# Turning tiles in the tail of a graph and feed-forward kernel: TensorE turns replaced by transposing DMA transfers

**Profile.** One profiled execution on the slowest core, in us unless ns is written; L12 is line 12 of the kernel. 1 busy time (PEld: TensorE's weight loads), 2 busy tenths in 40 slices (PEclk: granted clock), 3 DMA queues, 4 the chain that ended last, 5 costly groups with the idle time before them and its releaser, 6 DMA issues.

```text
span 1271.1 us, 18190 instructions
## 1 busy us (share of the span) xinstructions
PE 1193.1 (94%) x7204; PEld 636.9 (50%) x7204; DVE 670.8 (53%) x1342; ACT 427.2 (34%) x547; POOL 148.2 (12%) x235
## 2 busy tenths in 40 slices
PE   3899999995999999997999999999999999999993
PEld 2455554553666666673444555555444444444441
DVE  7888885876555555566652432231344343444343
ACT  4355455543544444453453113222212011111110
POOL 3000000243000000004331000000000121112100
PEclk9999999997999999999899999999999999999996
DMA  9600013255987777666542112411122200011001
GB/s 365 273 31 30 22 35 131 82 228 206 319 292 235 241 237 237 208 218 207 197 137 74 52 34 68 132 67 37 63 100 84 100 1 34 34 51 50 34 17 46
DMA packets 53227, 159.05 MB, mean 125 GB/s; under 512 B 6122, under 2 KB 6506, under 8 KB 53136
## 3 DMA queue, kind: packets, MB, share of 16 engines
q1 hardware_dynamic: 35760, 94.17, 21.3%
q0 software_dynamic: 9024, 33.56, 7.6%
q10 hardware_dynamic: 8352, 30.09, 6.9%
HBM read 109.68 MB, written 48.11 MB: 124 GB/s over the span
## 4 chain that ended last, share of the span: by engine, by line
PE 68%; DMA 2%; DVE 2%; ACT 1%; issue 1%; POOL 1%; ACTq 0%; DVEq 0%; SPq 0%; POOLq 0%
PE ps_t L1852 8%; PE ps_e L1349 8%; PE ps_t L1882 8%; PE ps_t L1834 8%; PE ps_t L1807 8%; PE ps_e L1334 8%; PE ps_t L1901 7%; PE ps_t L1844 7%; PE ps_t L1921 3%; PE ps_e L1317 2%; PE ps_t L1930 2%; DMA BIG<-results,slot_i 1%; DMA results<-BIG 1%; PE ps_t L1794 1%; PE ps_t L1891 0%
## 5 line engine op out<-in xcount | busy, mean ns | idle before, releaser
L1349 PE MATMUL ps_e<-BIG 128*128 128x512 f16 (+1 forms) x576 | 128.1, 379 | 0.0
L587 PE MATMUL ps_l<-BIG 128*128 128x512 f16 x480 | 113.6, 387 | 6.2 <-DVE BIG L741 3.9
L1382 DVE SCALAR_TENSOR_TENSOR BIG<-BIG 128x1024 f16<-128x1024 f32 x68 | 82.3, 1224 | 64.1 <-ACT BIG L1203 63.4
L1807 PE MATMUL ps_t<-BIG 128*128 128x512 f16 x480 | 108.1, 386 | 6.9 <-ACT BIG L1700 6.9
L1334 PE MATMUL ps_e<-BIG 128*128 128x336 f16 (+2 forms) x864 | 111.3, 290 | 1.5 <-ACT BIG L1208 1.0
L1882 PE MATMUL ps_t<-BIG,X 128*128 128x512 f16 x480 | 105.2, 379 | 0.0
L1852 PE MATMUL ps_t<-BIG,X 128*128 128x512 f16 x480 | 103.9, 379 | 0.0
L1834 PE MATMUL ps_t<-BIG 128*128 128x512 f16 (+2 forms) x576 | 103.0, 340 | 0.0
L1334 PEld LDWEIGHTS ps_e<-BIG 128*128 128x128 f16 x864 | 79.7, 98 | 33.0 <-ACT BIG L1208 1.2
L633 PE MATMUL ps_l<-BIG 128*128 128x512 f16 x400 | 88.4, 379 | 0.9 <-DVE BIG L914 0.9
L1349 PEld LDWEIGHTS ps_e<-BIG 128*128 128x128 f16 (+1 forms) x576 | 58.9, 104 | 59.1
(11 more groups left out here) (246 smaller groups left out, 1551.0 us busy)
## 6 DMA issues: line engine op xcount, KB each, us to landing
BIG<-w SPq DMA_DIRECT2D x60, 512.0 KB, 4.5
xs<-BIG SPq DMA_DIRECT2D x3, 3584.0 KB, 31.2
X<-x SPq DMA_DIRECT2D x18, 512.0 KB, 8.3
results<-BIG ACTq DMA_DIRECT2D x16, 512.0 KB, 5.1
stage_t<-s SPq DMA_DIRECT2D x32, 256.0 KB, 3.5
g_row<-xs ACTq DMA_DIRECT2D x14, 512.0 KB, 4.7
rows<-BIG SPq DMA_DIRECT2D x10, 512.0 KB, 2.8
xres<-X ACTq DMA_DIRECT2D x10, 512.0 KB, 3.8
```

The costliest lines, as they stand in the source:

```text
L587: mm = pe.matmul(h_ps[:, h, :], xT[:, j % 2, a, k, :], w[:, k, b, h * HALF:(h + 1) * HALF], start=bool(first and (j or i % 3 == 0)), stop= ...
L1349: mm = pe.matmul(y_ps(m)[:, h * HALF:(h + 1) * HALF], hT[:, a, k, at:at + n], w2s[:, k, b, h * HALF:(h + 1) * HALF], start=(k == 0 and a + ...
L1382: dve.scalar_tensor_tensor(lo_, src, WS, hi_, ALU.mult, ALU.subtract).then_inc(w_lo, 1)
L1807: mm = pe.matmul(ps[:, 4 + 2 * (j % 2) + h, :], XT[:, k, a, j * P:(j + 1) * P], halves[:, h, k, b, :], start=(k == 0 and a + b == 0), stop ...
```

**Old kernel.**

| | before |
|---|---|
| time, median of three runs (lowest, highest) | 1272.5 us (1272.08, 1273.69) |
| the profiled execution: its own time, its span | 1272.79 us, 1271.1 us |
| TensorE matmul busy | 1193.1 us (94%) |
| VectorE / ScalarE / GpSimd busy | 53% / 34% / 12% |
| mean granted TensorE clock | 0.979 |
| first loop of the tail | about 577 to 707 us |
| last loop of the tail | 998 us to the end |

**Computes.**

```python
x = x + L0_gnn(layernorm(x)); x = x + L0_ffn(layernorm(x))       # before the tail (its last merge is in the tail)
def sage(h, W_self, W_neigh, b):
    mean = segment_sum(h[src], dst) * deg_inv[:, None]
    return h @ W_self + mean @ W_neigh + b
n = layernorm(x)
x = x + sage(relu(sage(n, W_self0, W_neigh0, b0)), W_self1, W_neigh1, b1)
n = layernorm(x)                                                  # bitlinear: activations to whole numbers, weights to -1, 0, 1
x = x + bitlinear(silu(bitlinear(n, w_gate)) * bitlinear(n, w_up), w_down)
```

**Modification.** ScalarE issues a transposing DMA transfer (`dma_start_transpose`) in the three places: one of 128 x 2048 float16 for each merged tile (high and low part together), one of 128 x 1024 for the normalized whole numbers and one of 128 x 512 for the gated ones. The turns on TensorE and the copies of them by ScalarE are gone; the waits that stood on them stand on the transfers' semaphores. `XT` has its high/low index outermost now.

```diff
-                XT = BIG[:, 0:20480].rearrange("p (k a n) -> p k a n", k=KD, a=2)
+                XT = BIG[:, 0:20480].rearrange("p (a k n) -> p a k n", k=KD, a=2)
...
 # ScalarE, norm(j)
                         if j >= 2:
-                            act.wait_ge(turned, 2 * j - 2)
+                            act.wait_ge(x_turned[j % 2], 16 * (j // 2))
                         act.activation(n16[:, j % 2, 0, :], n32[:, j % 2, :], ACT.Copy).then_inc(hi_ok, 1)
-                    def put(j):
-                        for a, done in ((0, put_hi), (1, put_lo)):
-                            act.wait_ge(turned, 2 * j + 1 + a)
-                            act.activation(XT[:, :, a, j * P:(j + 1) * P], ps[:, 2 * (j % 2) + a, :].bitcast(F16).rearrange("p (k n) -> p k n", k=KD),
-                                           ACT.Copy).then_inc(done, 1)
+                    def turn(j):
+                        act.wait_ge(lo_ok, j + 1)
+                        act.dma_start_transpose(XT[:, :, :, j * P:(j + 1) * P].rearrange("p a k n -> p (a k) n"),
+                                                n16[:, j % 2, :, :].rearrange("p a d -> p (a d)")).then_inc(x_turned[j % 2], 16)
...
                             for s in range(2):
                                 act.wait_ge(experts_.stored[s], 16 * 12)
-                            put(0)
+                            turn(0)
                         if j < NT:
                             norm(j)
                         if 2 <= j <= NT:
-                            put(j - 1)
+                            turn(j - 1)
...
 # ScalarE, last loop
-                            act.wait_ge(q_turned, i + 1)
+                            act.wait_ge(whole_ok, i + 1)
                             if i:
                                 act.wait_ge(up_ok, i)
-                            act.activation(qT[:, :, :], ps[:, 0, :].bitcast(F16).rearrange("p (k n) -> p k n", k=KD), ACT.Copy).then_inc(q_out, 1)
+                            act.dma_start_transpose(qT[:, :, :], whole[:, :]).then_inc(q_turned[i % 2], 16)
                         if n >= 2:
                             i = n - 2
-                            act.wait_ge(v_turned, i + 1)
+                            act.wait_ge(v_whole, i + 1)
                             if i >= 2:
                                 act.wait_ge(down_ok, i - 1)
-                            act.activation(gT[:, i % 2, :, :], ps[:, 0, 0:HALF // 2].bitcast(F16).rearrange("p (k n) -> p k n", k=4), ACT.Copy).then_inc(v_out, 1)
+                            act.dma_start_transpose(gT[:, i % 2, :, :], gq[:, i % 2, :]).then_inc(v_turned[i % 2], 16)
...
 # TensorE, first loop
                     def first(j, hs):
-                        pe.wait_ge(put_hi, j + 1)
-                        pe.wait_ge(put_lo, j + 1)
+                        pe.wait_ge(x_turned[j % 2], 16 * (j // 2 + 1))
...
-                    turn(0)
                     for j in range(NT):
-                        first(j, range(1))
-                        if 0 < j < NT - 1:
-                            turn(j + 1)
-                        first(j, range(1, 2)).then_inc(g0_ok, 1)
-                        if j == 0:
-                            turn(1)
+                        first(j, range(2)).then_inc(g0_ok, 1)
...
 # TensorE, last loop
-                            for k in range(KD):
-                                mm = pe.transpose(ps[:, 0, :].bitcast(F16)[:, k * P:(k + 1) * P], whole[:, k * P:(k + 1) * P], ident[:, :])
-                            mm.then_inc(q_turned, 1)
...
-                            for k in range(4):
-                                mm = pe.transpose(ps[:, 0, :].bitcast(F16)[:, k * P:(k + 1) * P], gq[:, i % 2, k * P:(k + 1) * P], ident[:, :])
-                            mm.then_inc(v_turned, 1)
...
-                            pe.wait_ge(q_out, i + 1)
+                            pe.wait_ge(q_turned[i % 2], 16 * (i // 2 + 1))
...
-                            pe.wait_ge(v_out, i + 1)
+                            pe.wait_ge(v_turned[i % 2], 16 * (i // 2 + 1))
```

More of the change, by code:

```diff
@@ L1530, in tail @@
                 xres = nc.dram_tensor("xres", (NP, D), F32, kind="Internal").ap()
-                names = "ones_ok row_ok row_out row_chain c0_in c0_ok degree_ok added stats moments root n32_ok hi_ok lo_ok turned put_hi put_lo"
-                (ones_ok, row_ok, row_out, row_chain, c0_in, c0_ok, degree_ok, added, stats, moments, root, n32_ok, hi_ok, lo_ok, turned,
-                 put_hi, put_lo) = (sem(f"t_{n}") for n in names.split())
+                names = "ones_ok row_ok row_out row_chain c0_in c0_ok degree_ok added stats moments root n32_ok hi_ok lo_ok"
+                (ones_ok, row_ok, row_out, row_chain, c0_in, c0_ok, degree_ok, added, stats, moments, root, n32_ok, hi_ok, lo_ok) = (sem(f"t_{n}") for n in names.split())
                 names = "w_hi w_lo g0_ok g0_hi g0_lo self_ok u_ok agg_ok t_ok v_ok hh_ok hl_ok g1_ok g1_hi g1_lo"
@@ L1540, in tail @@
                  rounded, whole_ok) = (sem(f"t_{n}") for n in names.split())
-                names = "q_turned q_out k_ok up_ok gate_free v_first v_chain v_whole v_turned v_out down_ok x_ok"
-                q_turned, q_out, k_ok, up_ok, gate_free, v_first, v_chain, v_whole, v_turned, v_out, down_ok, x_ok = (
+                names = "k_ok up_ok gate_free v_first v_chain v_whole down_ok x_ok"
+                k_ok, up_ok, gate_free, v_first, v_chain, v_whole, down_ok, x_ok = (
                     sem(f"t_{n}") for n in names.split())
@@ L1545, in tail @@
                 t_in = [sem(f"t_in{r}") for r in range(2)]
+                x_turned, q_turned, v_turned = ([sem(f"t_{n}{r}") for r in range(2)] for n in "x_turned q_turned v_turned".split())
                 def bank1(u):
@@ L1626, in _ @@
                     pool.wait_ge(lo_ok, NT)
-                    pool.wait_ge(turned, 2 * NT)
+                    for r in range(2):
+                        pool.wait_ge(x_turned[r], 16 * NT // 2)
                     def magnitudes(i):
@@ L1769, in _ @@
                             act.activation(n32[:, i % 2, :], XR[:, i % 4, :], ACT.Identity, bias=shift[:, i:i + 1], scale=rstd[:, i:i + 1]).then_inc(m32_ok, 1)
-                            act.wait_ge(q_turned, i + 1)
+                            act.wait_ge(whole_ok, i + 1)
                             if i:
                                 act.wait_ge(up_ok, i)
-                            act.activation(qT[:, :, :], ps[:, 0, :].bitcast(F16).rearrange("p (k n) -> p k n", k=KD), ACT.Copy).then_inc(q_out, 1)
+                            act.dma_start_transpose(qT[:, :, :], whole[:, :]).then_inc(q_turned[i % 2], 16)
                         if n >= 2:
                             i = n - 2
-                            act.wait_ge(v_turned, i + 1)
+                            act.wait_ge(v_whole, i + 1)
                             if i >= 2:
                                 act.wait_ge(down_ok, i - 1)
-                            act.activation(gT[:, i % 2, :, :], ps[:, 0, 0:HALF // 2].bitcast(F16).rearrange("p (k n) -> p k n", k=4), ACT.Copy).then_inc(v_out, 1)
+                            act.dma_start_transpose(gT[:, i % 2, :, :], gq[:, i % 2, :]).then_inc(v_turned[i % 2], 16)
                 @block.tensor
                 def _(pe):
[L1785 to L1792, removed]
-                            for k in range(KD):
-                                mm = pe.transpose(to[:, k * P:(k + 1) * P], n16[:, j % 2, a, k * P:(k + 1) * P], ident[:, :])
-                            mm.then_inc(turned, 1)
                     def first(j, hs):
-                        pe.wait_ge(put_hi, j + 1)
-                        pe.wait_ge(put_lo, j + 1)
+                        pe.wait_ge(x_turned[j % 2], 16 * (j // 2 + 1))
                         if j == 0:
@@ L1806, in first @@
                                 for a, b in ((0, 0), (0, 1), (1, 0)):
-                                    mm = pe.matmul(ps[:, 4 + 2 * (j % 2) + h, :], XT[:, k, a, j * P:(j + 1) * P], halves[:, h, k, b, :],
+                                    mm = pe.matmul(ps[:, 4 + 2 * (j % 2) + h, :], XT[:, a, k, j * P:(j + 1) * P], halves[:, h, k, b, :],
                                                    start=(k == 0 and a + b == 0), stop=(k == KD - 1 and a == 1))
@@ L1833, in _ @@
                                 for c_, wd_ in REAL if i else COLS:
-                                    mm = pe.matmul(self_ps[:, c_:c_ + wd_], halves[:, 2 if i < 4 else 0, k, b, at], XT[:, k, a, c_:c_ + wd_],
+                                    mm = pe.matmul(self_ps[:, c_:c_ + wd_], halves[:, 2 if i < 4 else 0, k, b, at], XT[:, a, k, c_:c_ + wd_],
                                                    start=(k == 0 and a + b == 0), stop=(k == KD - 1 and b == 1))
@@ L2051, in _ @@
                             dve.wait_ge(v_chain, 5 * i + 5)
+                            if i >= 2:
+                                dve.wait_ge(v_turned[i % 2], 16 * (i // 2))
```

(2 more changed lines are left out.)

**Forecast.** TensorE was taken to bound the tail. First loop +5 to +6 us and last loop -4 us sum to +1 to +2; slower transfers' larger cost put the likeliest case at +5, 1278 us, range 1262 to 1306.

**After the run.** The edit hardly moved the run time (+0.45%).

| | before | after |
|---|---|---|
| time, median (lowest, highest) | 1272.5 us (1269.39, 1273.69), 7 runs | 1277.63 us (1275.19, 1279.70), 7 runs |
| ratio after to before, 95% interval | | 1.0045 [1.0032, 1.0058] |
| profiled execution: its time, its span | 1272.79, 1271.1 us | 1279.70, 1278.0 us |
| TensorE matmul busy | 1193.1 us | 1178.5 us |
| mean granted TensorE clock | 0.979 | 0.971 |

A forecast was written before the change was run, and what follows sets the result against it.

The forecast's parts named there:

- The first two turns are waited for, about 5 us lost: First loop's start: turns 0 and 1 land near 593.3 and 610.2; about 6 us late, 5 after a turn saved.
- the plain store's 3.8: Plain 512 KB store on ScalarE's queue, 3.8 us to landing; doubled to 8 us as the estimate for a merged tile's transfer.
- From then on nothing won or lost in the first loop: First loop, later tiles: turns land 12.3 us after the product two tiles back; mean period 11.35 us against 11.26 before.
- The last loop: 9 us won by the turns, 5 lost in the drain, 4 in all: Last loop: transfers hide, about 9 us of turns won; drain waits bare, +2.5 and +2.7 us; loop -4 us.
- a skew upwards: First loop: slower transfers cost much more than faster ones give; at 10 us a tile, about 8 us more lost.
- The way to the faster side: Transfers of 3.8 us: first loop wins 7 us against 4 lost at its start, last wins 5; about 1264 us.

The follow-up runs named there:

- the kernel with two tiles on TensorE: Against the kernel after: merged tiles 0 and 1 turned on TensorE and copied by ScalarE again, all other transfers kept; 1271.11 us, ratio to before 0.9997.
- the kernel with that order of issue: Against the kernel after: tile 1's turn issued before tile 2's norm, its low part made before tile 2's merge; 1272.41 us, ratio to before 0.9992.

**Why the kernel is 0.45% slower, and why the forecast of 1278 us held.**

The main cause is the start of the tail's first loop. The first merged tile's transposing transfer leaves amid a burst of gathers of the expert results, and TensorE has nothing to do until it lands. It took 16.1 us to land, and a gather issued beside it 15.5 us where the kernel before had a median of 5.8. The norm of tile 2 came late by that, and tile 1's turn, which ScalarE issues behind it, left late too and took 11.8 us more. TensorE waited 16.3 and then 6.6 us, and tile 1's products began 15.6 us later in the stage than before. With the next gathers held back until the first transfer had landed, it took 8.4 us: the gathers are what slowed it. As a plain copy of the same bytes beside the gathers it took 10.6 us, so part of the delay belongs to transposing beside them. With the first four tiles turned on TensorE again and all else left as changed, the kernel took 1264.2 us, 13.4 under the change and 0.7% under the kernel before, and the stage's start was as early as before: the start is where the loss lies. With all ten merged tiles turned on TensorE again and only the last loop changed, it took 1267.8 us, 4.3 under the kernel before.

Point by point:

- *The first two turns are waited for, about 5 us lost.* The right place, but three times as much: 15.6 us. The forecast took every merged tile's transfer to land in 8 us, twice the plain store's 3.8. The median was 7.3, so the estimate was good for the loop, but at its start the transfer was slower and slowed the gathers in turn. That chain, from a transfer through a gather, a merge and a norm to the next transfer, was not in the forecast.
- *From then on nothing won or lost in the first loop.* It won 6.4 us. ScalarE was taken to issue a turn 4.3 us after the product two tiles back; in the profile that is about 2.7 us (634.39 to 637.10), and with 7.3 us to landing the transfer hides under a product of 10.4. The forecast also left out the clock: behind the two waits at the start TensorE ran for a while at the lower of its two levels (granted clock 0.50), and the products took 4.5 us longer than at full clock, against 2.9 us in the kernel before.
- *The last loop: 9 us won by the turns, 5 lost in the drain, 4 in all.* The sum is right, 3.8 us in the profiles and 4.3 with this loop changed alone; both terms were too large. A full iteration fell from 24.85 to 24.18 us, 0.67 for twelve turns, so a turn in a running TensorE cost about 56 ns and not the 81 to 107 ns of busy time that its row gives. From the end of the first loop to the drain that made 5.8 us. The drain lost 2.0 us and not 5.2: the transfers landed in 3.3 and 2.5 us, where 4.5 and 4 were assumed.
- *The total.* Forecast: +5 to +6 in the first loop, -4 in the last, and a skew upwards that put the likeliest case at +5. Measured in the profiles: +9.3 and -3.8; by medians +5.1. In the first loop two errors of about 10 and 6 us went against each other. The sum alone gave only +1 to +2; what brought it to +5 was the allowance for transfers that are slow throughout the loop, and slow was the start alone. So the direction and the places were right for a reason, and that 1278 us was hit is largely luck.
- *The way to the faster side* was transfers as quick as a plain store, 3.8 us, and about 1264 us. Its condition was not met in any run: the transposing transfers had a median of 7.3 us. Even plain copies of the same bytes in the first loop, which leave the turning out, had 7.6, and that kernel ran 1268.2 us in a single run.

The Trainium skill, "Advanced Engine Details and Errata", section "X-Bar Transpose (TRN2)", says that transposing DMAs are as fast as regular ones. This case's traces agree for the median, 7.3 us beside 7.6 for plain copies of the same bytes and pieces; at the start, beside the gathers, they do not: 16.1 beside 10.6. Against a plain transfer in larger pieces they do not agree either: the store of a merged tile, of the same 512 KB, had a median of 5.2 us in the same loop.

Not settled: why transposing packets stretch so beside gathers, and why the kernel with two tiles on TensorE spreads over 8 us from run to run.

**What to carry to other kernels.**

A turn moved from a busy TensorE to a DMA transfer is won only where its landing is hidden; count the places where it is waited for bare, the start and the drain of each loop, and consider turning those tiles on TensorE (at the start that paid here; for the drain it was not tried). Before adding transfers to a stage, look at what else its DMA engines carry then, and at who stands behind those transfers in each engine's program: a gather that is slowed can come back as a wait on another engine. Size a removed matmul by the change of the loop's period, not by its row's busy time.

**What the runs showed of the hardware.**

- A transposing transfer is many packets of 256 bytes or less (11296 of them for 2.77 MB in 1060 to 1230 us). With nothing else on its queue, in that part of the last loop, a packet took 20.7 ns (8.6% x 16 x 170 us / 11296 packets); in the first loop's start beside the gathers it took 62 ns and with the gathers held back 32 ns, and a plain one of the same size took 27 ns beside the gathers. The three figures of the start are means of ScalarE's queue, in which some 5% of the packets are larger ones.
- The instruction on ScalarE that issues one lasts 1.25 us for 128 x 1024 in the last loop, 1.9 to 5.7 us for 128 x 2048 in the first loop, and 12.7 us for turn 1 where it was issued with turn 0 still in flight (the row below, from the kernel with that order of issue), against 0.6 to 0.7 for the plain copies; in the kernel after no other instruction of ScalarE begins within one in the first loop.

```profile
597.68 12.73 ACTq L1700 DMA_TRANSPOSE BIG<-BIG  x1
```
